# Two PSUM banks for the broadcast expert weights and an earlier first weighted step in a macaron block

**Trace summary.** How to read it: one execution, slowest core, us unless ns; L and a number is a source line. 1 busy time by engine, 2 the same in 40 slices (tenths; PEclk the granted TensorE clock), 3 DMA queues, 4 the chain that set the end, 5 groups by cost and what they waited for, 6 DMA issues and landing times.

```text
span 418.6 us, 5898 instructions; the slowest of 8 cores (407.5 to 418.6 us)
## 1 busy us (share of the span) xinstructions
PE 384.3 (92%) x1893; PEld 239.5 (57%) x1893; DVE 262.5 (63%) x642; ACT 203.6 (49%) x495; POOL 177.6 (42%) x150
## 2 busy tenths in 40 slices
PE   5989899998979999999999999998948999799996
PEld 3543456676635656656665565654516567567773
DVE  1685468559857656667665665766456446985565
ACT  3552112546547646656666465644616344344442
POOL 1238100367563364444444236507300165555551
PEclk9989999999999999999999999999978999999999
DMA  6930000590000000000000000210451000000000
GB/s 148 274 114 2 0 0 2 170 333 0 2 0 0 27 26 27 27 25 14 27 26 19 21 25 27 72 58 0 126 136 43 0 1 2 1 1 27 1 0 27
DMA packets 7278, 19.16 MB, mean 46 GB/s; under 512 B 1648, under 2 KB 2544, under 8 KB 6992
## 3 DMA queue, kind: packets, MB, share of 16 engines
q1 hardware_dynamic: 6096, 15.44, 12.5%
q0 software_dynamic: 432, 3.15, 2.5%
q10 hardware_dynamic: 720, 0.20, 0.2%
HBM read 15.04 MB, written 3.74 MB: 45 GB/s over the span
## 4 chain that ended last, share of the span: by engine, by line
PE 60%; DMA 10%; DVE 10%; POOL 7%; issue 7%; ACT 3%; SPq 2%; DVEq 0%; POOLq 0%; ACTq 0%
PE misc_ps L751 7%; PE gate_or_scores L705 4%; PE out_or_transposed L728 4%; DMA stage<-in_w_ffn 4%; PE up_or_scores L705 4%; PE out_or_transposed L594 4%; PE weights_or_transposed L728 3%; DMA w_split_scratch<-w 3%; PE qk_ps L453 3%; DMA inv_bc<-inv_scratch 3%; PE misc_ps L764 2%; PE weights_or_transposed L585 2%; PE up_or_scores L453 2%; PE up_or_scores L455 2%; PE up_or_scores L454 2%
## 5 line engine op out<-in xcount | busy, mean ns | idle before, releaser
L1065 POOL TENSOR_TENSOR hidden_lo<-hidden,hidden_hi 128x512 fp32r<-128x512 f32 x44 | 58.7, 1334 | 70.4 <-ACT hidden_hi L924 70.1
L918 ACT ACTIVATE hidden<-gate_or_scores 128x512 f32<-128x512 f32 x60 | 35.8, 598 | 78.6 <-PE gate_or_scores L455 65.4
L1369 DVE TENSOR_TENSOR hidden<-hidden,up_or_scores 128x512 f32<-128x512 f32 x60 | 41.0, 684 | 43.1 <-PE up_or_scores L455 36.1
L751 PE MATMUL misc_ps<-e_cols,v 128*64 128x512 f32 (+3 forms) x256 | 40.6, 459 | 8.4 <-DVE stage L1445 4.7
L1141 POOL TENSOR_TENSOR swapped<-swapped,rot_q 128x512 f32<-128x512 f32 x16 | 20.4, 1276 | 65.5 <-DVE swapped L1413 65.5
L1348 DVE TENSOR_TENSOR hidden<-hidden,weights_or_transposed 128x512 f32<-128x512 f32 x57 | 38.8, 681 | 6.4 <-PE weights_or_transposed L585 6.4
L924 ACT CAST hidden_hi<-hidden 128x512 fp32r<-128x512 f32 x51 | 31.2, 613 | 4.1 <-DVE hidden L1348 3.7
L1420 DVE TENSOR_REDUCE neg_max<-gate_or_scores 128x1 f32<-128x256 f32 (+2 forms) x64 | 27.5, 480 | 8.8 <-PE gate_or_scores L705 8.7
L986 ACT COPY e_cols<-out_or_transposed 128x512 f32<-128x512 f32 x32 | 18.8, 588 | 28.4 <-PE out_or_transposed L728 28.4
L751 PEld LDWEIGHTS misc_ps<-e_cols,v 128*64 128x64 f32 x256 | 16.4, 141 | 28.0 <-issue 17.6
L1420 DVE TENSOR_REDUCE neg_max<-up_or_scores 128x1 f32<-128x256 f32 (+2 forms) x64 | 27.5, 480 | 7.4 <-PE up_or_scores L705 7.4
(11 more groups left out here) (218 smaller groups left out, 892.5 us busy)
## 6 DMA issues: line engine op xcount, KB each, us to landing
inv_bc<-inv_scratch SPq DMA_DIRECT2D x32, 128.0 KB, 2.9
stage<-in_w_ffn SPq DMA_DIRECT2D x2, 768.0 KB, 15.2
stage<-in_w_attn SPq DMA_DIRECT2D x3, 512.0 KB, 7.8
w_split_scratch<-w SPq DMA_DIRECT2D x2, 768.0 KB, 13.6
w_split_scratch<-w SPq DMA_DIRECT2D x1, 1536.0 KB, 14.1
w<-w_split_scratch POOLq DMA_DIRECT2D x2, 768.0 KB, 6.4
w<-w_split_scratch POOLq DMA_DIRECT2D x1, 1536.0 KB, 11.7
stage<-in_w_ffn SPq DMA_DIRECT2D x2, 576.0 KB, 11.6
```

The lines of the kernel that those rows point to most:

```text
L751: last = nc.tensor.matmul(o_ps[e * D:(e + 1) * D, k * P:T], v[:, k, 2 * hp + e, :], e_cols[e][:, cols], start=(k == 0), stop=(part == 2), ...
L918: nc.scalar.activation(hidden_at(k)[:], gate_ps[k % 2][:], ACT.Silu).then_inc(silu_done, 1)
L1065: tt(lo[:], hidden_at(k)[:], hi[:].bitcast(F32), ALU.subtract).then_inc(lo_up, 1)
L1369: nc.vector.tensor_mul(h[:], h[:], up_bank(k)[:]).then_inc(up_used, 1)
```

**Timings so far.**

- median of 3 runs: 420.48 us (418.16 to 422.45)
- profiled execution: time, span of its slowest core: 420.44 us, 418.6 us
- spans of the 8 cores in it: 407.5 to 418.6 us
- PE, DVE, ACT, POOL busy: 92%, 63%, 49%, 42%
- first broadcast of weights, last down product of the first turn: start 36.61 us, end about 74.5 us
- idle of PE just before broadcasts (L585), 20 to 85 us: 2.7 us: three times 0.9, each released by DVE L1348
- GpSimd's split of a chunk of 3 steps, of 4 steps (L1071): 2.62 us, 3.44 us
- rstd and diagonal of the second sequence (L1052, L1056): start 31.71 us, 1.03 + 1.04 us

**Task.**

```python
x = x + 0.5 * ffn(layernorm(x))      # first layer: the change acts here
x = x + attention(layernorm(x))      # 16 heads of 64, causal, rotary
x = x + 0.5 * ffn(layernorm(x))

def ffn(x):                          # x: (16, 512, 128) float32
    scores = sigmoid(x @ gate_w.T)                      # 32 experts, 4 groups
    topk_idx, topk_w = top8_of_two_best_groups(scores + gate_bias, scores)
    topk_w = topk_w / (topk_w.sum(-1) + 1e-20) * 2.5
    outs = [(silu(x @ g[e].T) * (x @ u[e].T)) @ d[e].T for e in range(32)]
    return sum_of_chosen(topk_w, outs) + shared_mlp(x)
```

**Change tried.** The broadcast weights of the first turn alternate between two banks, and a broadcast waits for the weighing two before it. The first weighted step is 8 (was 10), and up to two are made up in a step (was three). The second sequence's centring result and scaling use the logits' bank instead of the bank that now holds the odd broadcasts, and its variance moves from step 5 to step 8, with VectorE's read of it at step 9 (was 6). Steps 11 and 12 use split weights instead of whole ones, and GpSimd splits the chunk of steps 9 to 12 ahead of the second sequence's rstd and diagonal.

```diff
--- before.py
+++ after.py
@@ -70,8 +70,8 @@
 
 LAG = 2
 DOWN_LAG = 3
-FIRST_WEIGHTED = {0: 10}
-CATCH_UP = 3
+FIRST_WEIGHTED = {0: 8}
+CATCH_UP = 2
 RING = 8
 PARTS = 4
 
@@ -79,9 +79,9 @@
 IN_E_COLS = 6
 SHIFT = (RING - 2 - SEQS * STEPS) % RING
 
-CHUNK_ORDER = (1, 2, 0, 3, 5, 4)
+CHUNK_ORDER = (1, 2, 0, 3, 4, 5)
 EARLY_CHUNKS = 2
-WHOLE_GATES = (0, 6, 7, 8, 9, 10, 11, 12)
+WHOLE_GATES = (0, 6, 7, 8, 9, 10)
 WHOLE_DOWNS = STEPS
 UP_BANKS = 4
 EARLY_HIDDEN = 8
@@ -276,6 +276,8 @@
                 return (up_ps[0], up_ps[1], wbc_ps, out_ps)[k % UP_BANKS]
             return up_ps[k % 2]
 
+        def wbc_bank(k):
+            return (wbc_ps, qk_ps)[k % 2] if k < STEPS else wbc_ps
 
 
 
@@ -303,8 +305,9 @@
         t_banks = (wbc_ps, out_ps)
         qk_ps, misc_ps = bank("qk_ps"), bank("misc_ps")
         o_ps = misc_ps
-        norm_ps = (misc_ps, qk_ps, misc_ps, misc_ps, misc_ps, misc_ps)
-        var_ps_at = [qk_ps[:, 0:SUB]] * 3 + [up_ps[1][:, SPARE:SPARE + SUB], gate_ps[1][:, SPARE:SPARE + SUB],
+        norm_ps = (misc_ps, misc_ps, misc_ps, misc_ps, misc_ps, misc_ps)
+        var_ps_at = [qk_ps[:, 0:SUB], misc_ps[:, 0:SUB], qk_ps[:, 0:SUB],
+                     up_ps[1][:, SPARE:SPARE + SUB], gate_ps[1][:, SPARE:SPARE + SUB],
                                             qk_ps[:, 0:SUB]]
         route_ps = (misc_ps, misc_ps, misc_ps, misc_ps)
 
@@ -459,6 +462,7 @@
 
                     if n < 2:
                         pe.wait_ge(x_loaded[n], 16)
+                        need(pe, logits_taken, n)
                     elif n < 4:
                         pe.wait_ge(tile_done, n - 1)
                         if n == 2:
@@ -476,6 +480,7 @@
                     pe.wait_ge(squared, n + 1)
                     if n == 1:
                         pe.wait_ge(centered, n + 1)
+                        pe.wait_ge(w_t_up, 1)
                     for j in range(SUB):
                         last = nc.tensor.matmul(var_ps_at[n][:, j:j + 1], sq[:, j * P:(j + 1) * P], mean_col[:],
                                                 start=True, stop=True)
@@ -514,6 +519,7 @@
                     pe.wait_ge(split_up, r + 1)
                     if r == 0:
                         pe.wait_ge(consts, 16 * len(LATER))
+                        pe.wait_ge(centered, 2)
                     if r == 2:
 
                         pe.wait_ge(o_up, HEAD_PAIRS - 1)
@@ -581,8 +587,8 @@
                         if g == SEQS:
                             pe.wait_ge(e_dve, (UNITS - ON_ACT) * HEAD_PAIRS)
 
-                    need(pe, hidden_up, routed(k) - 1)
-                    nc.tensor.matmul(wbc_ps[:], sel_expert[:, (p - 1) * P:p * P], w_t[g % 2][:],
+                    need(pe, hidden_up, routed(k) - (2 if k < STEPS else 1))
+                    nc.tensor.matmul(wbc_bank(k)[:], sel_expert[:, (p - 1) * P:p * P], w_t[g % 2][:],
                                      start=True, stop=True).then_inc(wbc_up, 1)
 
                 def down_mm(k):
@@ -634,7 +640,7 @@
                     if g == 0:
                         if p == 4:
                             center_mm(1)
-                        if p == 5:
+                        if p == FIRST_WEIGHTED[0]:
                             var_mm(1)
                         if p == 10:
                             rstd_mm(1)
@@ -1103,9 +1109,9 @@
                             chunk_low(CHUNK_ORDER[2])
                             chunk_low(CHUNK_ORDER[3])
                         if p == 6:
+                            chunk_low(CHUNK_ORDER[4])
                             rstd_step(1)
                             diag_step(1)
-                            chunk_low(CHUNK_ORDER[4])
                             chunk_low(CHUNK_ORDER[5])
                         if p == 12:
                             xn_low(1)
@@ -1345,7 +1351,7 @@
                     dve.wait_ge(up_used, j + 1)
                     dve.wait_ge(wbc_up, routed(j))
                     h = hidden_at(j)
-                    nc.vector.tensor_mul(h[:], h[:], wbc_ps[:]).then_inc(hidden_up, 1)
+                    nc.vector.tensor_mul(h[:], h[:], wbc_bank(j)[:]).then_inc(hidden_up, 1)
 
                 def hidden_low(j):
                     dve.wait_ge(hi_up, splits(j))
@@ -1377,7 +1383,7 @@
                     if (g, p) in PLAN:
                         routing(*PLAN[g, p])
                     if g == 0:
-                        if p == 6:
+                        if p == FIRST_WEIGHTED[0] + 1:
                             take_var(1)
                         if p == 10:
                             scale(1)
```

**Estimate beforehand.** TensorE was taken to bound the first turn: 1.7 us head, 3.3 us waits and 0.6 us split products make 5.6 us. With one half for a clock fall leaving 3.9, it took 4.7: 415.8 us, range 413.0 to 418.8 us.

**Outcome.** Change in run time: -1.1%.

The changed kernel takes 417.64 us (median of 15 runs, lowest 414.4) beside 422.75 us of the kernel before on the same occasions; the ratio is 0.9886, 95% interval 0.9858 to 0.9915, which is 4.8 us less (3.6 to 6.0). The ratio leaves out slow executions, as one of 460.0 us of the changed kernel, so it is not the quotient of the two medians; the profiled executions with one bank (421.1 us, median 416.1) and with the variance back (421.3 us, median 418.3), further down, are slow ones too, and only stages of them are compared.

The account below looks back on a forecast made before the run.

Parts of the forecast that it names:

- a new fall of the clock: Behind the new TensorE wait near 29 to 30.5 us: a clock fall would leave a 3.9 us gain; chance one half.
- The first broadcast, set by VectorE: First weighted step: broadcast starts at about 30.5 us instead of 36.61, after VectorE's products of steps 0 to 7; gain 1.7 us.
- The waits before the second broadcast: Steps with three weighted steps: TensorE idles 0.85 us until VectorE has read the one bank; removing this gains about 3.3 us.
- Split instead of whole products: Steps 11 and 12: four products at 3 x 0.23 us each instead of 0.86 us; gain 0.6 us.
- The clock behind the wait at step 5: After that wait the clock fell to 0.50 and 0.67, costing about 1.7 us; this loss lies inside the 1.7 us head.
- What the move of the variance is worth: Step 5: TensorE's 1.86 us wait for the second sequence's centred copy goes; the eight small products, 1.02 us, only move.
- The way to a slower kernel: GpSimd: variance, pow and diagonal come late behind the fourth weight chunk, the second turn waits; with low clock 422 us.

**Why the prediction was right, and what it missed.**

The forecast was 415.8 us, 4.7 us faster than the 420.48 us known then; measured were 417.64 us and a ratio of 0.9886 to the kernel before on the same occasions, 4.8 us faster. **The main cause: TensorE bounds the first turn, and the change takes waits out of it: counted from the first split product to the last down product, the turn fell from a mean of 56.6 us to 51.9 us over the eight cores.** Of these 4.7 us, 3.9 are the waits before the second broadcast of a step and whole products turned into split ones. The rest is the clock: behind a wait at step 5 it fell on five of the eight cores before, at 1.7 us each, 1.1 us on the mean core, and it no longer does. About 0.3 us goes the other way, as TensorE now waits before the first broadcast.

Most of the mechanism was right, but part of the way to the right size was luck. The forecast added up 5.6 us on the slowest core (1.7 for the earlier first broadcast, the fall of the clock included, 3.3 for the waits, 0.6 for the split products) and took 4.7 because it gave one half to a new fall of the clock that would leave 3.9. No core had such a fall; the mean came out at 4.7 because three of the eight cores had had no fall before and gained only 3.5. And it did not see that 1.2 us would be given back behind the turn.

- **The first broadcast, set by VectorE.** VectorE must have multiplied the hidden values of steps 0 to 7 before it. Forecast: it starts at 30.5 us on a core whose first split product starts at 15.65, so 14.85 us behind it, and TensorE stands about 1.5 us there. Measured: 14.8 us on all eight cores, with a wait of 1.14 us. The step was right; the products of steps 6 and 7 run at 0.6 us each from start to start, not 0.69. Four products and the variance moved behind the first broadcast, 4.2 us (forecast 4.4). What is left is 2.0 us on core 4 (20.97 - 14.78 - 4.2), where the forecast had 1.7; on the three cores whose clock had not fallen it is a loss of about 0.3 us (18.64 - 14.77 - 4.2).
- **The waits before the second broadcast, 3.3 us.** The size was right: with the second bank alone the stretch from first broadcast to last down product fell from 36.8 to 33.4 us. What took them away in the changed kernel was named only as the bank. But making up two instead of three lays the two broadcasts of a step apart, one before the up product and one after the down products (32.95 and 34.89 us on core 4, where the kernel before had 1.24 us between them), so VectorE has read the bank in between. With the changed kernel put back to one bank the stretch is 37.27 against 37.10 us: the bank is worth 0.17 us there. The two parts of the change are substitutes, and either removes the waits.
- **Split instead of whole products, 0.6 us.** Not run alone. In the changed kernel the stretch from first broadcast to last down product is 37.1 us. It holds four products of 0.86 us and a variance of 0.79 us more than the 36.8 us before, so 36.8 + 4.2 - 37.1 = 3.9 us of waits and product time have gone, which agrees with 3.3 and 0.6.
- **The clock behind the wait at step 5.** Forecast: the wait goes, and the fall of the clock behind it with it, unless the new wait before the first broadcast brings one of its own, to which one half was given. This chance was mis-sized. In the four kernels that have the wait at step 5, the clock fell to 0.50 behind it on 17 of 32 cores (5 of 8 before, 3 with the second bank alone, 5 in the changed kernel with the variance back, 4 in the kernel before with an early save). In the four without it, it fell on none of 32, though 24 of those cores have the new wait before the first broadcast (1.14 us on 20 of them). A fall costs 1.7 us: before, with equal waits, the turn is 55.4 us without and 57.1 with it. So the gain of the turn is 5.2 to 5.8 us on the five cores that had fallen, near the 5.6 of the sum, and 3.5 us on the three others, where the forecast did not look: it had read only the slowest core.
- **What the move of the variance is worth.** The forecast counted a wait of 1.86 us. That was the longest of the eight; the other cores waited 1.21 to 1.57 us. Alone in the kernel before, the move gained 1.06 us in the turn besides the clock. In the changed kernel it gained nothing at a full clock: with the variance back at step 5 the one core with a full clock took 51.9 us as well, although it had waited 1.69 us, and a core with the usual wait would have taken 51.4 us by an estimate from a core that fell (53.1 less 1.7). The value of the move in the turn is the clock: with the variance back, five cores fell and took 53.1 to 54.7 us. In the whole kernel this is not settled: with the variance back it is at 0.9925 of before instead of 0.9886, but the intervals overlap, and the mean core's span was no longer (410.7 against 411.7 us).
- **What was not foreseen: 1.2 us given back at the save.** The split weights are saved to DRAM once the last down product of the turn is done, and the forecast took everything behind the turn to shift with it. From the last down product to the attention's first projection the mean core took 23.0 us before and 24.2 after, up to 25.3, because ScalarE may overwrite the weights only when the save has landed. With the save started before the end of the turn it is 22.9 us on all eight cores. The save became slower, not later in its stage. What changed is how close together neighbouring cores end the turn, each counted from its own start: 0.1 to 0.9 us apart after, 1.8 to 4.6 before. Part of that is the turn, which now takes the same time on every core; part is that in the profile of the kernel before they had also started their first split products 0.3 to 2.5 us apart, and after at most 0.9. Over six kernels with the save in its old place, seven pairs of cores (0 and 1, 2 and 3, and so on) ended the turn 2.5 us or more apart and lost at most 0.5 us together beyond the 22.86 us that each needs from the last down product to the first projection without such a wait; ten pairs ended within 1 us of each other and lost 1.0 to 3.6 us together. Cores four apart (0 and 4, and so on) show no such rule: six of their pairs within 0.6 us of each other lost 0.5 to 3.4 us, but one 3.3 us apart still lost 1.7. That the two of a pair slow each other is what this pattern says, if the cores start together; no run moved one core alone, so it is argued, not shown. The Trainium skill, "HBM Reference", section "Specifications (TRN2)", says that the two cores of a memory domain share its bandwidth; the pattern agrees with it.
- **Also not foreseen: a fall of the clock behind that longer wait.** In the changed kernel four cores waited 1.92 to 2.88 us for the attention's weights, and their clock fell to 0.50 at 93 to 96 us; the four that waited 0.46 to 1.75 us kept theirs, as did all eight before. From the first projection to the first product of the attention's probabilities with the values these four took 41.9 to 42.5 us, the others 41.5: 0.4 us more on the mean core.
- **The way to a slower kernel**, the second sequence's diagonal coming too late behind the fourth weight chunk, did not happen: TensorE's waits list nothing there between 20 and 70 us but the 1.1 us before the first broadcast.

Taken together, 4.7 us less in the turn, 1.2 us more at the save and 0.4 us more behind it leave 3.1 us on the mean core. Its span, averaged over the executions that enter the ratio, fell by 3.9 us (415.5 to 411.7), and the time, which is that of the slowest core, by 4.8 (3.6 to 6.0). What makes up the difference is not shown. The attention's length differs from core to core by about 8 us in one profile, partly with how often the clock falls there.

**What to carry to other kernels.**

When a wait comes from one buffer, look at the order of its two uses before adding a second one: spreading them over the step removed 3.3 us here without the bank, and both together were worth 0.17 us more. Read a stage on all cores, not the slowest alone: a fall of the clock behind a short wait made the same edit worth 5.2 us on some cores and 3.5 us on others. Don't take a stage's gain for the kernel's: the save started early took 1.2 us out of its stage, and the whole kernel was no faster. When a change makes cores run alike, look next at the first transfer that they all start at the end of that stage.

**What the runs showed of the hardware.**

- A wait of TensorE of 0.96 to 1.86 us at step 5, with TensorE busy before and after, was followed 1.7 to 2.6 us after its end by about 3.4 us at a granted clock of 0.50 (1.2 GHz) on 17 of 32 cores. The length didn't decide: cores with 1.69 and 1.70 us stayed up, and cores with 0.96 fell. A wait of 1.14 us before the first broadcast, some 5 us later in the turn, was followed by no fall on 20 cores; what makes the difference is open. A fall cost 1.7 us of the turn (57.1 against 55.4 us, with equal waits). The Trainium skill, "TensorE: Matmul & The Clock Gate", section "What's actually happening", has the same two levels and lets activity decide between them; the 0.50 and 1.00 of the traces agree with it.
- Between 22 and 39 us, 18 cores in four profiled executions on one chip showed a steady 0.81 for 3.8 to 15.1 us, among them kernels with and without the wait. It came in pairs: always on both of cores 0 and 1, 2 and 3, 4 and 5 or 6 and 7. The same page of the Trainium skill, under "Seeing it yourself", names a limit of 13 of 16 pulses (0.8125) for a die on which several cores run dense products; the level agrees, but here it was at times on two of a die's four cores alone and ended while the dense products went on, and what set it off no run shows. A core at 0.81 lost less than its share where VectorE set the pace: from first split product to first broadcast it took 14.77 us like the others, in the changed kernel with one bank.
- The same save took 14.2 and 15.9 us to land at the end of the turn and 6.5 and 8.2 us in the middle of it, where no loads of weights compete.
